# Two small causal attentions: heads by 64-row halves, paired scores, single trial banks, one result bank

**Profile.** The page is one execution under the profiler, slowest core; times in us unless marked ns, Lnnn a source line. Parts: engine busy times, 40 slices in busy tenths (PEclk is TensorE's granted clock), DMA queues, the critical chain, the costliest instruction groups (busy, mean ns, idle before and its releaser), DMA issues. The chain is left out here.

```text
span 2303.1 us, 39037 instructions
## 1 busy us (share of the span) xinstructions
PE 1954.1 (85%) x12097; PEld 1216.2 (53%) x12097; DVE 1590.8 (69%) x3396; ACT 1152.6 (50%) x2099; POOL 761.9 (33%) x500
## 2 busy tenths in 40 slices
PE   6699999569999999999624369999986599998998
PEld 4267777336666666666412233444445334443776
DVE  5969999545555656565488667676737577774898
ACT  1055555236666666666412123666653246666554
POOL 0347776325565555555300020000014200000665
PEclk9999999779999999999857667999998689999999
DMA  1056666100000000000000041101032500110664
GB/s 41 0 128 145 151 144 144 42 3 1 3 2 2 0 2 2 0 2 0 11 0 0 9 140 19 30 17 24 14 67 48 145 15 15 28 28 2 154 150 104
DMA packets 56434, 105.48 MB, mean 46 GB/s; under 512 B 10132, under 2 KB 38324, under 8 KB 49192
## 3 DMA queue, kind: packets, MB, share of 16 engines
q1 hardware_dynamic: 55640, 103.76, 19.7%
q10 hardware_dynamic: 720, 0.79, 0.1%
HBM read 89.90 MB, written 14.55 MB: 45 GB/s over the span
## 5 line engine op out<-in xcount | busy, mean ns | idle before, releaser
L1306 POOL TENSOR_TENSOR a_e_lo_sb<-a_e_sb,a_e_hi_sb 128x1024 fp32r<-128x1024 f32 x192 | 351.5, 1835 | 325.6 <-ACT a_e_hi_sb L1448 323.8
L1989 ACT ACTIVATE a_e_sb<-a_ps 128x512 f32<-128x512 f32 (+3 forms) x784 | 343.9, 495 | 220.7 <-PE a_ps L1877 122.7
L2061 DVE TENSOR_REDUCE a_neg_max_sb<-a_pm 128x1 f32<-128x512 f32 (+3 forms) x768 | 382.1, 551 | 100.8 <-PE a_pm L1838 65.7
L989 POOL TENSOR_TENSOR e_hidden_sb<-e_prod_sb,e_share_sb 128x512 f32<-128x512 f32 x224 | 336.5, 1522 | 158.6 <-DVE e_prod_sb L953 124.4
L1836 PE MATMUL a_pm<-a_k_sb,a_q_sb 96*128 96x512 bf16 (+3 forms) x768 | 256.2, 351 | 26.5 <-DMA a_k_sb<-a_k_parts 22.4
L962 DVE TENSOR_TENSOR e_hid_lo_sb<-e_hidden_sb,e_hid_hi_sb 128x512 fp32r<-128x512 f32 x224 | 268.3, 1200 | 0.1
L1874 PE MATMUL a_ps<-a_q_sb,a_k_sb 97*128 97x512 bf16 (+3 forms) x768 | 246.1, 333 | 5.9 <-ACT a_e_sb L1989 5.4
L1463 ACT ACTIVATE a_e_sb<-a_ps 128x1024 f32<-128x1024 f32 x192 | 155.4, 809 | 174.8 <-PE a_ps L1359 174.8
L915 ACT ACTIVATE e_silu_sb<-e_pg 128x512 f32<-128x512 f32 x224 | 134.0, 598 | 197.5 <-PE e_pu L845 197.4
L1795 POOL COPY a_vv_sb<-a_v_sb 128x288 f32 (+1 forms) x16 | 7.1, 454 | 548.7 <-PE a_po L1905 478.8
L953 DVE TENSOR_TENSOR e_prod_sb<-e_pu,e_silu_sb 128x512 f32<-128x512 f32 x224 | 153.5, 685 | 26.0 <-ACT e_silu_sb L915 26.0
(11 more groups left out here) (332 smaller groups left out, 4003.7 us busy)
## 6 DMA issues: line engine op xcount, KB each, us to landing
e_share_sb<-e_shares SPq DMA_DIRECT2D x112, 512.0 KB, 6.3
e_gu_sb<-in_e_w SPq DMA_DIRECT2D x56, 128.0 KB, 5.4
a_q_parts<-a_q_part_sb SPq DMA_DIRECT2D x24, 256.0 KB, 3.3
a_q_sb<-a_q_parts SPq DMA_DIRECT2D x64, 96.0 KB, 3.1
e_dn_sb<-in_e_w SPq DMA_DIRECT2D x56, 64.0 KB, 6.0
a_k_parts<-a_k_part_sb SPq DMA_DIRECT2D x12, 256.2 KB, 4.0
a_k_sb<-a_k_parts SPq DMA_DIRECT2D x32, 96.1 KB, 3.3
a_k_parts<-a_k_part_sb SPq DMA_DIRECT2D x12, 256.0 KB, 3.7
```

The lines of the kernel that those rows point to most:

```text
L989: nc.gpsimd.tensor_tensor(hidden[:, g, :], prod[g % 2][:, :], share[par][:, columns(g)], ALU.mult).then_inc(hidden_done, 1)
L1306: nc.gpsimd.tensor_tensor(e_lo[slot][:, :, lo:], e[slot][:, :, lo:], e_hi[slot][:, :, lo:].bitcast(F32), ALU.subtract).then_inc(e_split, 1)
L1989: nc.scalar.activation(e[st % E_RING][:, g, lo:], ps[n % RING][:, lo:], ACT.Exp, scale=scale).then_inc(exp_done, 1)
L2061: nc.vector.tensor_reduce(out=dst, in_=bank[:, 0:hi], op=ALU.max, axis=AX.X, negate=True).then_inc(trial_read, 1)
```

**Starting point.**

| | us |
|---|---|
| median of 3 runs | 2300.39 (2299.91 to 2301.5) |
| profiled execution, its own time | 2304.71 |
| its span | 2303.1 |

**Task.**

```python
scores = jnp.einsum('bhqd,bhkd->bhqk', Q, K) / D_HEAD ** 0.5
causal = jnp.triu(jnp.full((S, S), -jnp.inf, dtype=scores.dtype), k=1)
scores = scores + causal
probs = jax.nn.softmax(scores, axis=-1)
out = jnp.einsum('bhqk,bhkd->bhqd', probs, V)
```

**Change tried.** A head's parts now lie on 48 rows and its maximum on the row behind them; two heads share the array, one on rows 0 to 48 and one on rows 64 to 112. A score slot is a pair of heads into two adjacent banks, and one exponential reads both. A trial is one head in one of three banks that it shares with the turned maxima and the turned results; the mask of a trial is added by VectorE, in the operation that takes the minimum, and no longer on TensorE. The mask of a score is two products of 64 rows for each head. The two result banks become one. Weighings run two steps behind the scores and directly behind them, trials behind the weighing, two to a slot (up to five in the first unit, which starts once the maxima of its first half are there). The row of maxima goes out in four transfers instead of one, and queries and keys of a unit come in four loads instead of eight.

```diff
+        self.first_key = 66 * null
+        shape = (HEADS // self.G, self.J, 2, 6 * width, BATCH)
+        self.q = nc.dram_tensor(f"{tag}_q_parts", (*shape, SEQ), BF16, kind="Internal").ap()
+        self.k = nc.dram_tensor(f"{tag}_k_parts", (*shape, self.keys), BF16, kind="Internal").ap()
...
-    RING = 3
-    LAG, E_RING = (1, 3) if h.small else (3, 6)
+    LAG, E_RING, BANKS, DELAY = 2, 4, 3, 4
...
+        trials += [("max", j, t, part) for t in range(half * HT, (half + 1) * HT) for part in range(half + 1) for j in range(J)]
...
+    own_at = {n: [m] for n, m in enumerate(asked[NSLOT - DELAY:])}
+    own_at[DELAY] = [turn_at[1]]
+    next_at = {n + DELAY: [m] for n, m in enumerate(asked[:NSLOT - DELAY])}
+    next_at[turn_at[0] + DELAY + 1].insert(0, turn_at[0])
+    own_copy, own_out = first_slot[H0 + LAG], first_slot[H0 + LAG + 1]
+    late_copy, late_out = first_slot[LAG], first_slot[LAG + 1]
...
+        body_at[n] = [("out", 0, 0)] * (n == own_out) + [("late", 1, 0)] * (n == late_out)
+        body_at[n] += [one for m in own_at.get(n, ()) for one in singles("own", m)]
+        body_at[n] += [one for m in next_at.get(n, ()) for one in singles("next", m)]
...
+        while waiting and len(first_at[n]) < 5 and normal.get(waiting[0], 0) <= n:
+            first_at[n].append(waiting.pop(0))
...
-        ps = [s.ps(f"{tag}_ps{i}", [P, GRP]) for i in range(RING)]
-        pm = [s.ps(f"{tag}_pm{i}", [P, GRP]) for i in range(RING)]
-        po = [s.ps(f"{tag}_po{i}", [P, GRP]) for i in range(2)]
...
+        pairs = [s.ps(f"{tag}_pair{i}", [P, 2, GRP]) for i in range(2)]
+        banks = [s.ps(f"{tag}_bank{i}", [P, GRP]) for i in range(BANKS)]
+        po = s.ps(f"{tag}_po", [P, GRP])
...
+            def put_max(i, b, half, is_last=False):
+                sp.wait_ge(trial_read, turned(2 * i + b, half, is_last))
+                for x in range(2):
+                    for j in range(J):
+                        at = (x * J + j) * HT
+                        dst = q[b][64 * x + MAX_ROW:64 * x + MAX_ROW + 1, j, half, :]
+                        sp.dma_start(dst, max_rows[half][at:at + HT, :]).then_inc(max_in[half], 16)
...
+            def try_max(i, b, at, one, is_last=False):
...
+                bank = banks[bank_of[one]]
+                wait_read(pe, u, user_before[is_last][at])
...
+                rows = head_rows(x, MAX_ROW)
+                if kind == "max":
...
+                    ins = nc.tensor.matmul(bank[:, 0:hi - lo], q[b][rows, j, t // HT, t % HT * P:(t % HT + 1) * P],
+                                           k[b][rows, j, KEYS + lo:KEYS + hi], start=True, stop=True)
...
+                    half = what[0]
+                    pe.wait_ge(trial_read, index(2 * i + b, done_at(of, half, is_last)) + 1)
+                    most = neg_max[half][:, :, :, :].rearrange("p x j t -> p (x j t)")
+                    ins = nc.tensor.transpose(bank[0:G * HT, 0:P], most, c.ident[:, :])
...
             def score(i, b, n):
...
+                pair = pairs[n % 2]
+                pe.wait_ge(exp_done, NSLOT + u * NSLOT + n - 1)
+                if st in (0, H0) and j == 0:
+                    pe.wait_ge(max_in[half], 16 * G * (u + 1))
...
+                    for x in range(2):
+                        rows = head_rows(x, ROWS)
+                        ins = nc.tensor.matmul(pair[:, x, lo:], k[b][rows, j, KEYS + t * P:KEYS + (t + 1) * P], q[b][rows, j, half, lo:],
+                                               start=True, stop=not diag)
+                    for half_of in range(2) if diag else ():
+                        for x in range(2):
+                            rows = head_rows(x, 64)
+                            ins = nc.tensor.matmul(pair[:, x, lo:lo + P], halves_b[rows, 0, half_of, :], halves_b[rows, 1, half_of, :],
+                                                   start=False, stop=half_of == 1)
...
             def weigh(i, b, st):
...
+                    pe.wait_ge(out_copied, 1 + 2 * u + half)
+                n = first_slot[st] + (0 if t == NULL else J - 1)
+                pe.wait_ge(exp_done, NSLOT + u * NSLOT + n + 1)
...
+            def unit(i, b, before, after):
...
+                for n in range(NSLOT):
                     score(i, b, n)
...
+                    if n in closes:
+                        st = closes[n]
                         if st >= LAG:
                             weigh(i, b, st - LAG)
                         elif before:
                             weigh(*before, NS - LAG + st)
+                    for one in body_at[n] if before else first_at[n]:
...
+                            try_max(i, b, place[is_last][one], one, is_last)
...
-                    nc.scalar.activation(e[st % E_RING][:, g, lo:], ps[n % RING][:, lo:], ACT.Exp, scale=scale).then_inc(exp_done, 1)
...
+                        nc.scalar.activation(e[e_at[st]][:, 2 * j:2 * j + 2, lo:], got[:, :, lo:], ACT.Exp, scale=scale).then_inc(exp_done, 1)
...
+                kind, *what = trials[m]
+                if kind == "max" and on_diagonal(m):
+                    j, t, part = what
+                    lo, hi = trial_keys(m)
+                    nc.vector.memset(mark[:, 16 + 2 * m + x:17 + 2 * m + x], 0.0)
+                    ins = nc.vector.tensor_tensor_reduce(
+                        out=dump[:, 0:hi - lo], in0=bank[:, 0:hi - lo], in1=above[:, GRP - (hi - lo):], scale=-1.0,
+                        scalar=neg_max_left[:, x, j, t % HT:t % HT + 1] if part else -MASKED, op0=ALU.add, op1=ALU.min,
+                        accum_out=neg_max[t // HT][:, x, j, t % HT:t % HT + 1])
+                elif kind == "max":
+                    j, t, part = what
+                    ins = nc.vector.tensor_reduce(out=neg_max_left[:, x, j, t % HT:t % HT + 1], in_=bank[:, :], op=ALU.max, axis=AX.X, negate=True)
```

More of the change, by code:

```diff
@@ L1003 @@
 class Heads:
+    G, J, OUT_ROWS = 4, 2, 32
+    MAX_ROW = 48
     def __init__(self, nc, tag, width, null):
         self.tag, self.width, self.null = tag, width, null
[L1008 to L1014, removed]
@@ L1022, in hold @@
-    def hold(self, s):
[L1025 to L1033, removed]
+        self.keys = SEQ + 2 * null
@@ L1093, in _ @@
                 for b in range(BATCH):
-                    with nc.allow_non_contiguous_dma(reason="the null key is a column"):
-                        sp.dma_start(full["k"][:, b, SEQ:SEQ + 1], c.dram[f"{tag}_k_null"]).then_inc(loaded, 16)
+                    with nc.allow_non_contiguous_dma(reason="the null key is two columns"):
+                        sp.dma_start(full["k"][:, b, 0:2], c.dram[f"{tag}_k_null"]).then_inc(loaded, 16)
+            if rope:
+                sp.dma_start(h.v_null_all[:, :, :], c.dram[f"{tag}_v_null"]).then_inc(stored, 16)
             load_route(sp)
-            n = 0
+            n = 16 * h.null
             for i, (name, parts, rows) in enumerate((("q", Q_PARTS, h.q), ("k", K_PARTS, h.k))):
@@ L1576, in stage_attend @@
     NS = len(steps)
-    H0 = sum(1 for half, _ in steps if half == 0)
-    slots = [(st, g) for st, (_, t) in enumerate(steps) for g in range(1 if t == NULL else G)]
+    H0 = NS - sum(half for half, _ in steps)
+    slots = [(st, j) for st, (_, t) in enumerate(steps) for j in range(1 if t == NULL else J)]
     NSLOT = len(slots)
-    slot_end = [max(n for n, (s_, _) in enumerate(slots) if s_ == st) + 1 for st in range(NS)]
-    trials = [] if h.small else [("project", x, part) for part in range(2) for x in "qk"]
@@ L1584, in stage_attend @@
-    NPR = len(trials)
+    first_slot = [slots.index((st, 0)) for st in range(NS)]
+    closes = {max(n for n, (at, _) in enumerate(slots) if at == st): st for st in range(NS)}
+    trials = []
     for half in range(2):
-        trials += [("max", g, t, part) for g in range(G) for t in range(half * HT, (half + 1) * HT) for part in range(half + 1)]
-        trials += [("null", half)] * h.null + [("turn", half)]
-    NT_ALL = len(trials)
+        trials += [("max", j, t, part) for t in range(half * HT, (half + 1) * HT) for part in range(half + 1) for j in range(J)]
+        trials += [("null", half)] * h.null
+        trials += [("turn", half)]
@@ L1589, in stage_attend @@
     turn_at = [trials.index(("turn", half)) for half in range(2)]
-    RING = 3
-    LAG, E_RING = (1, 3) if h.small else (3, 6)
[L1593 to L1598, removed]
+    NT = len(trials)
+    asked = [m for m in range(NT) if m not in turn_at]
+    assert len(asked) == NSLOT
+    own_at = {n: [m] for n, m in enumerate(asked[NSLOT - DELAY:])}
+    own_at[DELAY] = [turn_at[1]]
@@ new lines, in stage_attend @@
+    body = [one for n in range(NSLOT) for one in body_at[n]]
+    last_body = [one for one in body if one[0] != "next"] + [("late", 1, 0)]
+    B = len(body)
+    P0 = next(at for at, one in enumerate(body) if one[0] == "next")
+    M0 = B - P0
+    place = {is_last: {one: at for at, one in reversed(list(enumerate(of)))} for is_last, of in ((False, body), (True, last_body))}
```

(195 more changed lines are left out.)

445 lines of the change are left out of this document (133 added, 312 removed).

**Effect.** The edit cost 2.0% of the run time.

The changed kernel takes 2347.96 us (median of 4 runs, 2343.47 to 2349.15) against 2300.15 us before; the ratio is 1.0203, with a 95% interval of 1.0185 to 1.0221. It is some 48 us slower, where 70 us less were forecast.

A forecast was written before the change was run, and what follows sets the result against it. TensorE was taken to set the pace before and VectorE after, at 29 to 30 us a unit. The two small attentions together save 70 us: 2300 - 70 = 2230 us, range 2190 to 2275.

The forecast's parts named there:

- the 70 us of gain: Both small attentions together: the stage with the null key saving 35 to 40 us, the other going from 289 to 256.
- That TensorE sets the pace before, and is relieved: Second small attention: TensorE sets 34.3 us a unit; fewer masks and paired scores bring it to some 24 to 26.
- That VectorE becomes the limit at 26.4 us of work and a unit takes 29 to 30 us: Small attentions: VectorE's 25.4 us a unit plus about 1 for start values, and perhaps 3 idle, gives 29 to 30.
- 19.4 forecast: ScalarE, per unit: 24 wide exponentials of 809 ns mean take 19.4 us, instead of 48 of 495 ns, 23.8.
- the sum had 3: VectorE, per unit: result bank, three trial banks, maxima transfers and weighings between trials leave it idle perhaps 3 us.
- the way in which the forecast saw the kernel lose: TensorE stuck at single banks, scores waiting for maxima's transfers, units at 34 us; with dearer loads 2310 us; slower 0.07.
- That this pace holds for all units: Small attentions: a stage is 8 x 29.5 + 20 = 256 us; the null key's saves 35 to 40.
- The prediction priced the masked minimum by time: VectorE's trials: masked minimum repeats every 0.61 us at 512 columns, as the plain maximum does; the memset hides beneath it.
- That trials overlapped with the first scores shorten the start: Start of each stage: some 25 us with only trials before the first unit; trials now overlap the first scores.
- That the null key's stage saves 35 to 40 us: First small attention, about 315 us of the span: saves 35 to 40 us.
- the 256 forecast: Second small attention: 8 x 29.5 + 20 = 256 us where it was 289.
- The loads: Loads of 48 rows: named as dearer only in the adverse case of 2310 us, with units staying at 34.

The follow-up runs named there:

- the five variants: Changed kernel with VectorE's loop written out 2319.17 us; score products doubled 2352.43; both edits 2337.16; both loops written out 2322.04; that plus doubling in null key's stage 2304.99.

**Why the prediction was wrong.**

**The cause.** The change made the kernel 48 us slower mainly because of two things that its sum of work doesn't contain. VectorE stopped where its loop over the units jumps back: with that loop written out, and nothing else changed, the kernel took 2319.2 us instead of 2348.0. And TensorE's clock fell in the null key's stage: with both loops written out it took 2322.0 us, and with every pair of score products of that stage issued twice as well, 2305.0 us, against 2300.2 before the change. So 27 to 29 us were stops at VectorE's jumps back, with what follows from them (26.7 in the two stages' profiles, 29 by the medians), and about 17 us a TensorE clock that came back to full when the engine was given more work. Undone, these two bring the kernel back to the time before (ratio 1.0015, 0.9993 to 1.0037). They don't bring the 70 us of gain that were forecast: those were lost in the first units of both stages, in the null key's stage and in the loads.

**That TensorE sets the pace before, and is relieved: right.** In the second stage a unit (four heads of one sequence) took 33.5 us with TensorE busy for 32.4. After, one at full clock had TensorE busy for 26.6 us; 24 to 26 were forecast.

**That VectorE becomes the limit at 26.4 us of work and a unit takes 29 to 30 us: near, for an undisturbed unit of the second stage.** At full clock and without a stop these took 30.5 or 30.6 us, with 26.4 us of VectorE and 19.7 us of ScalarE (19.4 forecast). TensorE was as busy as VectorE, 26.5 us, but spent its gaps waiting for banks that VectorE had yet to read. Single trial banks, one result bank and the order cost about 4 us of idle, where the sum had 3; the way in which the forecast saw the kernel lose, TensorE stuck at these banks with units of 34 us, isn't what happened.

**That this pace holds for all units: wrong, twice.** This is the step that failed: the second stage was taken as eight times 29.5 us plus 20 us, and the null key's as 35 to 40 us shorter, with no term for the engines' programs or for the clock.

- *Code.* A masked minimum is three recorded VectorE instructions (a memset, the minimum itself, a read of the accumulator) in place of one maximum. The prediction priced the masked minimum by time, rightly at about the plain maximum, and not by its room in the program. A unit has 119 instead of 56 recorded instructions, the loop holds two units, and at the jump back VectorE stood 3.5 to 4.4 us with nothing to wait for, four times; the unit around it took about 5 us more. Written out, the loop has no such stop anywhere. The stops summed to 15.9 us and their removal brought 27 to 29. Part of the rest is the clock behind a stop: the second stage ran at 1.00 until the first one, which was followed by some 10 us at half clock, and below 1.00 for most of the time afterwards; without stops it kept 1.00 for a unit longer and then 0.90 to 0.95. The Trainium skill (Runtime: NRT & Kernel Launch, "Instruction fetch mechanics") says that a taken branch to code outside the window that is held forces a load before the engine can go on; by that rule, the trace agrees, with 3.5 to 4.4 us each. TensorE's loop showed no stop at its jump, and began to stop (4.0 and 4.1 us) in the null key's stage once its products were doubled.
- *Clock.* Before, TensorE was granted 1.00, that is 2.4 GHz, in every unit behind the first. After, it had 1.00 in one unit alone, and stretches at 1.2 GHz lay between (0.50 from 2000 to 2008 us). With the stops gone the null key's units took 35.6 us at 0.95, 37.8 at 0.86 and 40.1 to 40.4 at 0.79; filled with useless products they took 35.4 at 1.00. Below full clock TensorE is the limit again: busy 37.5 of 40.1 us. In the units of the changed kernel its weight loads wait often and briefly for trial banks, 6.6 and 4.4 us in one unit, none over 0.8 us. The Trainium skill (TensorE: Matmul & The Clock Gate, "A second HAM failure mode: psum-queue depth-cycling") tells of a clock that goes up and down when TensorE idles briefly and often between groups while it cycles through PSUM banks; the trace agrees that the clock goes up and down in such a kernel, but not that these waits decide it, since the unit with 6.6 and 4.4 us of them was at 1.00, as were the filled ones with 6.7 and 4.2. More work brought the clock back in the null key's stage; in the second stage the same filling left four units of five at 0.95. So what lowers the clock stays open.

**That trials overlapped with the first scores shorten the start: wrong.** The first units took 72.8 and 66.6 us at a mean clock of 0.60, where trials and first unit together had taken 62.1 and 62.2 us at 0.76 and 0.73. In the second stage the clock stayed at 0.50 until about 1922 us, 53 us from the stage's start; before it rose after some 34. Filling did not help there: with doubled products the first one took 77.0 us, still at 0.60. That the length of the first units is due to the clock is only argued; no run raised it there.

**That the null key's stage saves 35 to 40 us: wrong, also without stops and at full clock.** In the best of the runs, with both loops written out, the score products of this stage issued twice and every unit behind the first at 1.00, it took 316.8 us, where it had been 315.9. Its units went from 36.9 to 35.4 us, the last of them, which has no trials, from 32.2 to 26.9, and the first, filled too, grew from 62 to 77. A unit of this stage at full clock and without the filling was never seen; less the 1.6 us that filling cost at full clock in the second stage it would be an estimated 33.8 us, and the stage some 12 us shorter than before, still far from 35. The same run's second stage took 279.7 us, not the 256 forecast. Of the 24 us between, 13 are its first unit, 67.2 us, for which the sum leaves 54 (256 less six units of 29.5 and 25 for the last), and 11 the six units behind it, 30.5 us four times and then 33.0 and 33.4 at a clock of 0.90.

**The loads: missed.** The null key's parts, now with two columns of the null key instead of one, landed in 9.0 us each instead of 4.0. From the first store of the keys' parts to the first trial 23.6 us passed before, 32.5 in the changed kernel and 30.9 to 32.3 in the five variants, so this costs 7 to 9 us in all of them. It wasn't tried by itself.

**What to carry to other kernels.**

When an engine's loop body grows, count its instructions as well as its time, and look at the jump back: idle time put down to issue there, and instruction loads that go on after the first time around, show that the loop is no longer held; write it out or shorten it. When work is taken off TensorE, price what is left at both clocks, because an engine that set the pace at 2.4 GHz can set it again at 1.2 GHz with less work. Check an undisturbed unit against the sum first: in the second stage it fitted within about 1 us, and that sent the search to what came between the units. Do so for each stage: the null key's never had such a unit without the filling, and its part of the sum fell furthest short.

**What was not expected of the hardware.**

More work made a stage shorter: with some 50 more recorded products in a unit of the null key's stage, its units went from between 35.6 and 40.4 us down to 35.4, and the kernel from 2322.0 to 2305.0 us. In the second stage, where TensorE was busy for 26.5 of 30.6 us, the clock stayed at 1.00 for three units on end in one profile and for four in another and then fell without a stop or any other difference that the profile shows, while in a third the first two units already had 0.95. More work did not help there: filled, four units of five took 33.5 to 33.7 us at 0.95. What it takes to keep the clock is open.
